# Routers in another order, the first expert's weights loaded ahead, and products that nothing reads in TensorE's rests

**Profile.** One profiled execution on the slowest core, in us unless ns is written; L12 is line 12 of the kernel. 1 busy time (PEld: TensorE's weight loads), 2 busy tenths in 40 slices (PEclk: granted clock), 3 DMA queues, 4 the chain that ended last, 5 costly groups with the idle time before them and its releaser, 6 DMA issues. The chain is left out here.

```text
span 2783.8 us, 38252 instructions
## 1 busy us (share of the span) xinstructions
PE 2443.3 (88%) x11980; PEld 1429.3 (51%) x11980; DVE 2090.0 (75%) x4150; ACT 1427.4 (51%) x3040; POOL 656.4 (24%) x701
## 2 busy tenths in 40 slices
PE   6995899949988999869998589999669899969998
PEld 4773333227756555457775422222136555437776
DVE  3994777538968999279996188888348899639998
ACT  2553356615521777246664136677521477516665
POOL 2334132213317000034443300000005200014443
PEclk8997799969989999879998779999878999969999
DMA  2212111012212000024442611010222000014443
GB/s 65 83 57 75 32 50 47 8 42 104 77 38 50 1 1 1 8 98 156 147 143 58 161 42 33 27 34 9 34 58 46 5 1 1 8 34 145 150 143 120
DMA packets 104848, 166.61 MB, mean 60 GB/s; under 512 B 55170, under 2 KB 77570, under 8 KB 92850
## 3 DMA queue, kind: packets, MB, share of 16 engines
q1 hardware_dynamic: 87812, 162.77, 18.6%
q10 hardware_dynamic: 16896, 2.10, 0.5%
HBM read 145.36 MB, written 12.78 MB: 57 GB/s over the span
## 5 line engine op out<-in xcount | busy, mean ns | idle before, releaser
L1529 DVE TENSOR_REDUCE b1x_maxima<-b1x_m_bank 128x1 f32<-128x512 f32 x512 | 318.9, 682 | 57.5 <-PE b1x_m_bank L1463 56.6
L1549 ACT ACTIVATE b1x_probs<-b1x_e_bank 128x1024 f32<-128x1024 f32 x256 | 248.3, 1021 | 142.0 <-PE b1x_e_bank L1480 141.9
L1529 DVE TENSOR_REDUCE a1x_maxima<-a1x_m_bank 128x1 f32<-128x512 f32 (+3 forms) x384 | 191.3, 548 | 60.3 <-PE a1x_m_bank L1466 31.4
L1549 ACT ACTIVATE a1x_probs<-a1x_e_bank 128x1024 f32<-128x1024 f32 (+1 forms) x192 | 146.1, 813 | 133.4 <-PE a1x_e_bank L1480 133.2
L1463 PE MATMUL b1x_m_bank<-b1a_k_slot,b1a_q_slot 96*128 96x512 bf16 x512 | 186.6, 404 | 11.1 <-DMA b1a_q_slot<-scratch_q_parts 10.8
L1480 PE MATMUL b1x_e_bank<-b1a_q_slot,b1a_k_slot 128*128 128x512 bf16 x512 | 153.6, 383 | 0.9 <-ACT b1x_probs L1549 0.4
L1463 PE MATMUL a1x_m_bank<-a1a_k_slot,a1a_q_slot 96*128 96x512 bf16 (+3 forms) x384 | 121.3, 354 | 21.6 <-POOL a1x_mask L1414 12.8
L1495 PE MATMUL b1x_o_bank<-b1x_probs,b1a_v_aug 128*32 128x512 f32 x1024 | 136.4, 605 | 0.7 <-ACT b1x_probs L1549 0.7
L1463 PEld LDWEIGHTS b1x_m_bank<-b1a_k_slot,b1a_q_slot 96*128 96x128 bf16 x512 | 41.6, 98 | 166.7 <-DVE b1x_maxima L1529 128.8
L632 ACT ACTIVATE g1e_high<-g1e_hidden 128x512 fp32r<-128x512 f32 x128 | 81.0, 633 | 89.9 <-DVE g1e_hidden L665 89.9
L632 ACT ACTIVATE g2e_high<-g2e_hidden 128x512 fp32r<-128x512 f32 x128 | 81.0, 633 | 89.4 <-DVE g2e_hidden L665 89.3
(11 more groups left out here) (564 smaller groups left out, 6628.1 us busy)
## 6 DMA issues: line engine op xcount, KB each, us to landing
g1e_share<-scratch_combine SPq DMA_DIRECT2D x32, 1024.0 KB, 4.8
g2e_share<-scratch_combine SPq DMA_DIRECT2D x32, 1024.0 KB, 4.8
f1e_share<-scratch_combine SPq DMA_DIRECT2D x9, 1024.0 KB, 4.8
f2e_share<-scratch_combine SPq DMA_DIRECT2D x9, 1024.0 KB, 4.9
b1e_window<-scratch_bias_table SPq DMA_DIRECT2D x16, 320.0 KB, 4.7
a1a_k_slot<-scratch_k_parts SPq DMA_DIRECT2D x24, 192.0 KB
a1a_q_slot<-scratch_q_parts SPq DMA_DIRECT2D x24, 192.0 KB
b1a_k_slot<-scratch_k_parts SPq DMA_DIRECT2D x24, 192.0 KB
```

Of the source, the lines that this page charges most:

```text
L1529: dve.tensor_reduce(maxima[:, k0 // NC, col:col + 1], bank[:, 0:width], AX, ALU.max).then_inc(m_taken, 1)
L1549: act.activation(probs[u % 2][:, 2 * pair:2 * pair + 2, 0:width], e_bank[pair][:, :, 0:width], ACT.Exp, scale=scale).then_inc(exp_done, 1)
```

**Starting point.**

| | before |
|---|---|
| time, median of 3 | 2777.86 us (2774.49 to 2784.76) |
| profiled execution | 2785.57 us, span 2783.8 us |
| granted TensorE clock, mean | 0.915 |
| busy | PE 88%, DVE 75%, ACT 51%, POOL 24% |
| TensorE clock, 2480 to 2500 us (router g2r and start of its experts) | 0.50 |
| TensorE clock, 2505 to 2765 us (experts g2e) | 1.00 |
| TensorE clock, 1500 to 1510 us (norm b1n) | 0.50 |
| TensorE clock, 590 to 600 us (norm f2n) | 1.00 |
| share of one expert, from issue to landing | 4.8 us (f1e, g1e, g2e), 4.9 us (f2e) |
| last product of an experts phase to TensorE's next | 3.06 us idle (a1n, g1n), 3.13 us (b1n) |

**Computes.**

```python
def _L0_ffn_ref(x, ...):                      # E = 8, top 2, inner width 256, called twice
    scores = _softmax(xt @ gate_w.T)
    _, indices = jax.lax.top_k(scores + gate_bias, 2)
    weights = jnp.take_along_axis(scores, indices, axis=1)
    combine = (one_hot(indices, E) * weights[..., None]).sum(axis=1)
    for e in range(E):
        y = y + _mlp(xt, w1[e], w2[e], w3[e]) * combine[:, e:e + 1]
    return y + _mlp(xt, sw1, sw2, sw3)        # _mlp: (silu(x w1) * (x w3)) w2
...
def _L1_ffn_ref(x, ...):                      # E = 32, top 4, inner width 128, called twice
    x = x + window_attention(_rmsnorm(x, attn_norm_w))
    h2 = _rmsnorm(x, ffn_norm_w)
    topv, topi = jax.lax.top_k(h2 @ gate_w + gate_b, 4)
    gw = _softmax(topv)
    combine = zeros(N, E).at[arange(N)[:, None], topi].add(gw)
    return x + sum over e of combine[:, e] * ((silu(g) * u) @ W_down[e]),  (u, g) = h2 @ W_up[e]
...
x = x + 0.5 * _L0_ffn_ref(_layernorm(x))      # phases f1
x = x + _L0_attn_ref(_layernorm(x))           # a1
x = x + 0.5 * _L0_ffn_ref(_layernorm(x))      # f2
x = x + 0.5 * _L1_ffn_ref(_layernorm(x))      # g1
x = x + _L1_attn_ref(_layernorm(x))           # b1
x = x + 0.5 * _L1_ffn_ref(_layernorm(x))      # g2
```

**Modification.** The window routers (32 experts) no longer build combine by four comparisons with places. They mark every expert whose logit is above the fourth highest, or equal to it with a place that is not behind, by one scalar_tensor_tensor, and multiply the marks by the reciprocal of the sum and by the exponentials of all 32 shifted logits. The routers of eight keep their chain. The tiles and semaphores of the experts' weights move into an object that lives across router and experts; the first expert's weights are loaded, and cut into high and low parts, in the router phase. TensorE gets products whose result nothing reads: in the routers after named steps of VectorE's chain (39 in a window router, 31 in one of eight) and 14 behind the turn, all of 128x128 float32, and 12 of 128x512 in float32r behind the last product of an experts phase.

```diff
-def router(nc, tag, sbuf, h, cut_h, gate, bias, combine_dram, E, K, softmax_first):
+class ExpertParts:
+    def __init__(self, phase, weights, halves):
+        self.weights = weights
+        self.width, self.down_width = halves * 256, halves * 128
+        self.h_high, self.h_low = phase.sb("h_high", [128, T], F32R), phase.sb("h_low", [128, T], F32R)
+        self.w = [phase.sb(f"w{s}", [128, self.width]) for s in range(2)]
+        self.w_down = [phase.sb(f"w_down{s}", [128, self.down_width]) for s in range(2)]
+        self.w_high = [phase.sb(f"w_high{s}", [128, self.width], F32R) for s in range(2)]
+        self.w_low = [phase.sb(f"w_low{s}", [128, self.width], F32R) for s in range(2)]
+        self.down_high = [phase.sb(f"down_high{s}", [128, self.down_width], F32R) for s in range(2)]
+        self.down_low = [phase.sb(f"down_low{s}", [128, self.down_width], F32R) for s in range(2)]
+        self.w_loaded = [phase.sem(f"w_loaded{s}") for s in range(2)]
+        self.down_loaded = [phase.sem(f"down_loaded{s}") for s in range(2)]
+        self.w_high_done, self.w_low_done = phase.sem("w_high_done"), phase.sem("w_low_done")
+        self.down_high_done, self.down_low_done = phase.sem("down_high_done"), phase.sem("down_low_done")
+    def load(self, sp, k, slot):
+        sp.wait_ge(self.w_low_done, k + 1)
+        sp.dma_start(self.w[slot][:], self.weights[bass.ds(k, 1), :, 0:self.width].rearrange(
+            "e p c -> (e p) c")).then_inc(self.w_loaded[slot], 16)
+        sp.wait_ge(self.down_low_done, k + 1)
+        sp.dma_start(self.w_down[slot][:], self.weights[bass.ds(k, 1), :, self.width:].rearrange(
+            "e p c -> (e p) c")).then_inc(self.down_loaded[slot], 16)
+    def load_first(self, sp):
+        sp.dma_start(self.w[0][:], self.weights[0, :, 0:self.width]).then_inc(self.w_loaded[0], 16)
+        sp.dma_start(self.w_down[0][:], self.weights[0, :, self.width:]).then_inc(self.down_loaded[0], 16)
+    def high_of_first(self, act):
+        act.wait_ge(self.w_loaded[0], 16)
+        act.activation(self.w_high[0][:], self.w[0][:], ACT.Copy).then_inc(self.w_high_done, 1)
+        act.wait_ge(self.down_loaded[0], 16)
+        act.activation(self.down_high[0][:], self.w_down[0][:], ACT.Copy).then_inc(self.down_high_done, 1)
+    def low_of_first(self, pool):
+        pool.sem_inc(self.w_low_done, 2)
+        pool.sem_inc(self.down_low_done, 2)
+        self.cut_weights(pool, 0, 0)
+        self.cut_down(pool, 0, 0)
+        pool.wait_ge(self.w_low_done, 3)
+        pool.wait_ge(self.down_low_done, 3)
+    def cut_weights(self, pool, k, slot):
+        pool.wait_ge(self.w_high_done, k + 1)
+        pool.tensor_tensor(self.w_low[slot][:], self.w[slot][:], self.w_high[slot][:], ALU.subtract
+                           ).then_inc(self.w_low_done, 1)
+    def cut_down(self, pool, k, slot):
+        pool.wait_ge(self.down_high_done, k + 1)
+        pool.tensor_tensor(self.down_low[slot][:], self.w_down[slot][:], self.down_high[slot][:],
+                           ALU.subtract).then_inc(self.down_low_done, 1)
+SMALLEST = 2.0 ** -126
+def router(nc, tag, sbuf, h, parts, gate, bias, combine_dram, E, K, softmax_first):
...
+        idle = p.ps("idle", [128, 128])
...
+            def keep_busy(products):
+                for _ in range(products):
+                    pe.matmul(idle[:], sbuf["mean_w"][:], sbuf["ident"][:], start=True, stop=True)
+            for steps_done, products in ([(1, 8), (5, 6), (21, 11), (37, 3), (40, 3)] if softmax_first else
+                                         [(1, 8), (17, 11), (33, 3), (34, 5), (35, 3), (36, 3), (37, 3),
+                                          (40, 3)]):
+                pe.wait_ge(vec, steps_done)
+                keep_busy(products)
             pe.wait_ge(combine_done, 1)
             for t in range(NT):
                 mm = pe.transpose(turned[t // 4][0:E, chunk(t % 4, 128)], combine[:, t, :],
                                   sbuf["ident"][:])
                 if t % 4 == 3:
                     mm.then_inc(turned_done, 1)
+            keep_busy(14)
         @block.scalar
         def _(act):
             for n in range(NCH):
-                act.activation(cut_h[0][:, chunk(n)], h[:, chunk(n)], ACT.Copy).then_inc(high_done, 1)
+                act.activation(parts.h_high[:, chunk(n)], h[:, chunk(n)], ACT.Copy).then_inc(high_done, 1)
+            parts.high_of_first(act)
             act.wait_ge(shifted, 1)
             if softmax_first:
                 act.activation(scores[:], biased[:], ACT.Exp).then_inc(exp_done, 1)
             else:
-                act.activation(picked[:, :, 0:K], top[:, :, 0:K], ACT.Exp).then_inc(exp_done, 1)
+                act.activation(picked[:, :, 0:K], picked[:, :, 0:K], ACT.Exp).then_inc(exp_done, 1)
+                act.wait_ge(all_shifted, 1)
+                act.activation(scores[:], scores[:], ACT.Exp).then_inc(exp_done, 1)
             for n in range(NCH):
                 act.wait_ge(turned_done, n + 1)
                 act.activation(combine_T[:, chunk(n)], turned[n][0:E, :], ACT.Copy).then_inc(copied, 1)
...
             count[0] += NT
             dve.wait_ge(vec, count[0])
             done(dve.tensor_copy(placef[:], place[:]))
-            if not softmax_first:
-                done(dve.tensor_copy(col[:], top[:, :, 0]))
-                dve.tensor_tensor(top[:, :, 0:K], top[:, :, 0:K],
-                                  col[:].unsqueeze(2).to_broadcast([128, NT, K]),
-                                  ALU.subtract).then_inc(shifted, 1)
-                dve.wait_ge(exp_done, 1)
-                done(dve.tensor_reduce(total[:], picked[:, :, 0:K], AX, ALU.add))
-                done(dve.reciprocal(total[:], total[:]))
-                done(dve.tensor_tensor(picked[:, :, 0:K], picked[:, :, 0:K],
-                                       total[:].unsqueeze(2).to_broadcast([128, NT, K]), ALU.mult))
-            for k in range(K):
-                into = combine if k == 0 else hit
-                done(dve.tensor_tensor(into[:], over_tiles(sbuf["iota"][:, 0:E]),
-                                       over_experts(placef[:, :, k]), ALU.is_equal))
-                weight = scores[:] if softmax_first else over_experts(picked[:, :, k])
-                done(dve.tensor_tensor(into[:], into[:], weight, ALU.mult))
-                if 0 < k < K - 1:
-                    done(dve.tensor_tensor(combine[:], combine[:], hit[:], ALU.add))
-            dve.tensor_tensor(combine[:], combine[:], hit[:], ALU.add).then_inc(combine_done, 1)
+            if softmax_first:
+                for k in range(K):
+                    into = combine if k == 0 else hit
+                    done(dve.tensor_tensor(into[:], over_tiles(sbuf["iota"][:, 0:E]),
+                                           over_experts(placef[:, :, k]), ALU.is_equal))
+                    done(dve.tensor_tensor(into[:], into[:], scores[:], ALU.mult))
+                dve.tensor_tensor(combine[:], combine[:], hit[:], ALU.add).then_inc(combine_done, 1)
+                return
+            done(dve.tensor_copy(col[:], top[:, :, 0]))
+            dve.tensor_tensor(picked[:, :, 0:K], top[:, :, 0:K],
+                              col[:].unsqueeze(2).to_broadcast([128, NT, K]),
+                              ALU.subtract).then_inc(shifted, 1)
+            dve.tensor_tensor(scores[:], biased[:], over_experts(col[:]), ALU.subtract
+                              ).then_inc(all_shifted, 1)
+            done(dve.tensor_tensor(hit[:], over_tiles(sbuf["iota"][:, 0:E]), over_experts(placef[:, :, K - 1]),
+                                   ALU.is_gt))
+            done(dve.tensor_tensor(biased[:], biased[:], over_experts(top[:, :, K - 1]), ALU.subtract))
+            done(dve.scalar_tensor_tensor(out=combine[:].rearrange("p t e -> p (t e)"),
+                                          in0=hit[:].rearrange("p t e -> p (t e)"), scalar=SMALLEST,
+                                          in1=biased[:].rearrange("p t e -> p (t e)"), op0=ALU.mult,
+                                          op1=ALU.is_le))
+            dve.wait_ge(exp_done, 1)
+            done(dve.tensor_reduce(total[:], picked[:, :, 0:K], AX, ALU.add))
+            done(dve.reciprocal(total[:], total[:]))
+            done(dve.tensor_tensor(combine[:], combine[:], over_experts(total[:]), ALU.mult))
+            dve.wait_ge(exp_done, 2)
+            dve.tensor_tensor(combine[:], combine[:], scores[:], ALU.mult).then_inc(combine_done, 1)
         @block.gpsimd
         def _(pool):
-            pool.memset(ones[:], 1.0).then_inc(ones_set, 1)
-            pool.wait_ge(ones_set, 1)
+            if softmax_first:
+                pool.memset(ones[:], 1.0).then_inc(ones_set, 1)
+                pool.wait_ge(ones_set, 1)
             for n in range(NCH):
                 pool.wait_ge(high_done, n + 1)
-                pool.tensor_tensor(cut_h[1][:, chunk(n)], h[:, chunk(n)], cut_h[0][:, chunk(n)],
```

(85 more changed lines are left out.)

**After the run.** Change in run time: -1.6%.

The changed kernel takes 2738.11 us (median of 4, 2723.91 to 2739.03) against 2777.23 us before (median of 4): a ratio of 0.984 with an interval of 0.981 to 0.988, some 39 us less by the medians. The profiled execution took 2738.76 us, its span is 2737.0 us and its mean granted clock 0.941 (0.915 before). The profiled execution of before (2785.57 us) lay 8 us above its median, that of after on its median, so the two spans differ by 46.8 us, more than the medians do.

A forecast was written before the change was run, and what follows sets the result against it. The prediction took latency, not an engine's work, as the bound around the change. Window routers with their expert starts 17, mixtures of eight 12 and norms 21 summed to 50 us, so 2728 us, between 2714 and 2748.

The forecast's parts named there:

- the weights ahead: Start of the experts phases: weights loaded and cut earlier save 3.4 us each with 32 experts, about 5 with eight.
- the shorter vector chain: Window routers, best logit's copy to end of combine: 5.4 us instead of 9.5, so 4.1 less each.
- the term of the norms: Three norms behind experts: products bridging TensorE's 3.1 us rest win most of 8.0 us, 7 each, 21 in all.
- the turn: Window routers: with the turn at full clock the four copies run back to back, about 1.1 us less.
- the routers of 8: Two mixtures of eight: the router's chain stays and its turn gives 1 us each.
- its worst case: Routers: clock stays at 0.50, up to 39 products queue ahead of the turn; all but 2 us eaten, 2776 us.

**Why the prediction was right, and which of its terms was mis-sized.**

The forecast was 2728 us in a range of 2714 to 2748, faster with 0.94; measured are 2738 us, 39 us (1.4%) less than before. The direction and the two mechanisms that gave most, the weights ahead and the shorter vector chain, were right. The size was 10 us too good; the largest miss is the term of the norms, and two smaller ones, the turn and the routers of 8, gave nothing.

**The main cause.** The largest part is the start of the experts phases, where the first expert's weights now lie ready, loaded and cut in the router. With only the weights put back into the experts phases the kernel took 2751.6 us, 13.5 more, and these four phases grew by 17.4 us. The rest is the shorter vector chain of the two window routers (with the old chain 2744.6 us, 6.5 more, the routers 8.3 us longer), the products behind the experts (without them 2745.1 us, 7 more) and those in the routers (without them 2742.2 us, 4 more). The four add up to 31 us by medians and, with 3.1 us for each of three norms, to 42 us by the phases, around the 39 measured; the executions of one kernel scatter by 10 us and more, and only with the weights put back do all executions lie above those of the changed kernel, so the phases are the better measure of each.

**Experts phases: right.** The forecast took 3.4 us for each experts phase of 32 and 5 for each of 8, 17 in all; the phases lost 3.9, 2.1, 6.3 and 6.1, 18.2 together before rounding. As forecast, the share's own transfer is now what the first multiply by it waits for: 1.16 us in g2e (the experts behind the last router), where that multiply comes 4.93 us behind the phase's first product instead of 8.72. Before, TensorE idled 2.53 us there for the weights to be cut. The clock's part is the smaller one: without the router's products, the weights ahead, the phases gave back only 4.3 us. It is not independent, though: with the weights late TensorE rests 3.47 us for them, and the clock falls in that rest although products had filled the router. g2e gained 2.1 us where g1e gained 3.9, and its trace shows where the rest went. It was 3.8 us ahead at its first multiply by the share and still 3.7 at the last. Then the clock fell 0.5 us ahead of the last three products (0.80, 0.63 and 0.63 us instead of 0.50, 0.40 and 0.39), which cost 0.7 us. The 12 products behind them, which nothing reads, took 3.60 us (2.89 where the clock held), so that the store of the result was issued 3.65 us behind the last of the three instead of 3.1: another 0.6 us. The store took the last 0.4 us.

**Window routers (32 experts), vector chain: right.** Six wide operations and four small ones were forecast as 5.4 us instead of 9.5; measured are 5.08, with 0.69 us for a wide one.

**Window routers, turn: wrong.** The forecast took 1.1 us off for a turn (the transposition of combine on TensorE) at full clock. The turn did get faster (2.66 us instead of 4.22 from its first product to the last copy), but the 39 products issued ahead of it start at low clock, run for 11.40 us and hold TensorE until 1.6 us after combine is done, so nothing of it is left: in g1r, the first of these routers, 4.34 us pass from combine to the last copy, as many as with no products in the routers. The forecast had this queue, but only as the mechanism of its worst case with a clock that never rises; a clock that rises late is enough.

**Routers of 8: wrong by 1 us each.** The forecast let them gain 1 us; they stayed within 0.2 us. In f2r (the router of the second mixture of 8) the turn gained 1.5 us, and 0.7 went to the queue of products, 0.7 to slower logits (6.24 us instead of 5.59, at a mean granted clock of 0.56 instead of 0.64), 0.3 to the vector chain. The last is the weights ahead: GpSimd cuts them beside VectorE's chain. The first two lines are the changed kernel's, the last two those of before:

```profile
593.65 1.32 POOL L355 TENSOR_TENSOR f_w_low<-f_w,f_w_high 128x512 fp32r<-128x512 f32 x1
593.88 1.25 DVE L458 TENSOR_TENSOR f2r_biased<-f2r_scores,moe_bias 128x128 f32<-128x128 f32 x1
...
604.47 4.93 POOL L419 TENSOR_TENSOR f_h_low<-h,f_h_high 128x512 fp32r<-128x512 f32 x4
608.51 1.02 DVE L380 TENSOR_TENSOR f2r_scores<-f2r_scores,f2r_total 128x128 f32<-128x128 f32 x1
```

An addition of 128x128, 0.29 us in the kernel before, takes 1.25 us here, about as long as GpSimd's subtraction runs. Something like it was there before: the multiplication just ahead took 1.02 us beside GpSimd's cut of the activations, 0.39 now, so the net cost is the 0.3 us. The Trainium skill, "SBUF — State Buffer", section "Who interferes with whom", says that a VectorE instruction with two inputs in SBUF contends with a GpSimd one that reads SBUF, and that whichever comes second waits; the trace agrees: the addition starts 0.23 us behind the subtraction and ends 0.16 us after it.

**Norms: the products help, but the term was more than twice too large.** The forecast compared one norm at low clock (20.6 us) with one at full clock (12.6) and took 7 us for each of three, 21 in all. The step that failed is to take every norm behind experts as slow to its end without the products. The two profiled executions even show 19.5. But that is one draw: before the change all three norms happened to draw a long stretch at the lower clock in the profiled execution, 18 us or more from their first product on, and that execution was also 8 us above its median.

A kernel of twelve mixtures of 8 in a row, with and without the 12 products, gives eleven norms of each kind. Without them every norm begins at the lower clock (its first four instructions on TensorE take 3.69 to 3.75 us, not 1.96), but in six of eleven the clock is back within 5 us, and the norm takes 14.5 to 15.9 us; in the other five it takes 21.0 to 22.2. With the products eight take 13.2 to 13.3 us, and in three the clock falls in the middle and they take 17.8, as did b1n, the norm behind the third experts phase, in the changed kernel. The averages are 14.5 us with and 17.8 without, and the two kernels differ by 34.3 us, 3.1 per norm. So the term is about 9 us instead of 21. With 12 us less here, 4 us less in the routers and 1 us more in the experts phases the forecast of 50 us becomes some 35; the 4 us from there to the 39 measured are within the scatter of the executions.

The Trainium skill, "TensorE: Matmul & The Clock Gate", section "What's actually happening", puts it as "the default state is throttled, and activity releases the throttle". Here that holds for the fall: after 3.06 us of rest the four mean instructions take 3.75 us, with the rest filled 1.96; in three of the eleven norms without the products the clock had fallen already ahead of that rest, among the last few products of the experts phase. For the release the measurement differs: in one norm of the twelve mixtures TensorE was busy for 20.93 of 22.00 us, and the granted clock was 0.50 throughout.

**What to carry to other kernels.**

Before filling TensorE's rests, take away what makes them: loads and casts that need no result of the stage before belong into that stage, and that gave most here. Products that fill a rest belong where nothing queues behind them, neither a transposition nor the store of the result; here the first ones ran at the lower clock, so count them at that. And a clock effect that is read from one profiled execution is one draw: repeat the stage several times in a kernel of its own before a forecast rests on it.

**What the runs showed of the hardware that was not expected.**

- Identical instructions in an identical place differ by 7 us between executions. The first norm of the program, f1n, which no change touches, took 21.0 to 21.5 us in five of the profiled executions named here and 14.5 to 16.0 in three, by when the clock rose. The changed kernel's own executions lie between 2723.9 and 2739.0 us.
- A norm at full clock from its start can still lose it in its middle: in f5n, the fifth norm of the twelve mixtures with the products, the clock was 1.00 until about 803 and 0.51 for the next 10 us, with TensorE busy for all of them. The norm took 17.8 us instead of 13.2, in three of eleven cases.
- The clock can be low while TensorE works without a break. The changed kernel's stretches around the logits of f2r, the router of the second mixture (the logits run from 585.57 to 591.81 us; busy us of PE, PEld, DVE, ACT and POOL, then PEclk, DMA share, GB/s):

```profile
582.00:586.00 4.00, 2.76 (x9) 0.95 (x9) 2.10 (x4) 0.45 (x1) 1.04 (x1) 1.00 0.00 0
587.00:591.50 4.50, 4.50 (x23) 4.50 (x23) 0.00 (x0) 2.96 (x5) 4.42 (x4) 0.50 0.20 69
592.20:596.50 4.30, 4.30 (x20) 4.30 (x21) 3.75 (x23) 0.31 (x1) 3.51 (x4) 0.50 0.01 4
596.70:601.00 4.30, 4.30 (x41) 4.30 (x41) 3.65 (x35) 0.00 (x0) 0.00 (x0) 1.00 0.00 0
```

  TensorE idles 1.24 us ahead of the logits; for their first 0.80 us the clock is still 1.00, and for the other 5.44 us 0.50, though they keep TensorE busy. It is back at 1.00 some 4.4 us into the products that nothing reads, and in the last stretch twice as many of them pass.
